# Layer 2's attention mask added on VectorE instead of by matrix products on the transposed scores

## What was changed

VectorE writes a 128x1024 operand in each step of layer 2: the mask row of each query (times the large constant, less the row's smallest mask value), plus that query's rounded maximum of each head. This takes the place of the broadcast maximum in the eight subtracting products. The mask products on T and the mask copies in another layout go. The mask products on S stay, and now stand ahead of the transposed scores.

```diff
-        mask_g = ph.sb("mask_g", [P, PART, TK])
-        lowest_g = ph.sb("lowest_g", [P, PART])
...
-                for g in range(PART):
-                    sp.dma_start(mask_g[32 * g:32 * g + 32, :, :], A["mask"].rearrange("(i r) k -> r i k", i=PART)).then_inc(mask_in, 16)
...
-                ch(v.tensor_reduce(lowest_g[:], mask_g[:], AX.X, ALU.min))
-                ch(v.tensor_tensor(C.mask2_less[:, :, 0:TK], mask_g[:], lowest_g[:].unsqueeze(2).to_broadcast([P, PART, TK]),
-                                   ALU.subtract))
+                ch(v.tensor_scalar(C.mask2_far[:, 0:TK], mask_f[:], lowest[:], BIG * LIFT * LIFT, ALU.subtract, ALU.mult))
...
+            level = [ph.sb(f"level{i}", [P, 2, PART, P], BF16) for i in range(2)]
...
-                def mask_shifted(half, gg, i):
-                    ...
-                def mask(u, ahead, here):
-                    ...
+                def mask(u):
+
+                    apart(pe, C)
                     for i in range(PART):
                         for gg in range(2):
+                            last = mask_scores(u % 2, gg, i)
+                    last.then_inc(scores, 1)
...
                 def less_tops(n, u):
 
-                    pe.wait_ge(maxed, STEPS * n + u + 1)
+                    pe.wait_ge(levelled if masked == "mask" else maxed, STEPS * n + u + 1)
                     apart(pe, C)
                     for gg in range(2):
                         for j in range(PART):
-                            last = t.matmul(T[:, gg, j * P:(j + 1) * P], top[u % 2][:, gg, j:j + 1].to_broadcast([P, P]),
-                                            C.neg_ident[:], start=False, stop=j == PART - 1)
+                            far = level[u % 2][:, gg, j, :] if masked == "mask" else top[u % 2][:, gg, j:j + 1].to_broadcast([P, P])
+                            last = t.matmul(T[:, gg, j * P:(j + 1) * P], far, C.neg_ident[:], start=False, stop=j == PART - 1)
...
                             scores_of(0, 1 - par)
+                        if masked == "mask" and (u + 1 < STEPS or not last_group):
+                            mask(u + 1)
                         shifted_scores(n, u, par)
-                        if masked == "mask":
-                            mask(u, u + 1 < STEPS or not last_group, True)
                         less_tops(n, u)
...
                     v.tensor_reduce(top[u % 2][:], S[:, :, 0:GK].rearrange("p g (j k) -> p g j k", j=PART), AX.X, ALU.max)\
                         .then_inc(maxed, 1)
+                    if masked == "mask":
+                        level_of(n, u)
+
+                def level_of(n, u):
+
+                    dve.wait_ge(maxed, STEPS * n + u + 1)
+                    apart(dve, C)
+                    v.tensor_tensor(level[u % 2][:].rearrange("p g j k -> p (g j) k"),
+                                    C.mask2_far[:].unsqueeze(1).to_broadcast([P, 2 * PART, P]),
+                                    top[u % 2][:].rearrange("p g j -> p (g j)").unsqueeze(2).to_broadcast([P, 2 * PART, P]), ALU.add)\
+                        .then_inc(levelled, 1)
```

More of the change, by code:

```diff
@@ L229, in _ @@
                 ch(nc.gpsimd.memset(ones[:], 1.0))
-                ch(nc.gpsimd.memset(C.mask2_less[:, :, TK:], 0.0))
+                ch(nc.gpsimd.memset(C.mask2_far[:, TK:], 0.0))
                 ch(nc.gpsimd.memset(mask_copies[:], 0.0))
@@ L259, in _ @@
                 ch(v.tensor_tensor(C.lens[:], lens[:], len0[:], ALU.max))
-                dve.wait_ge(mask_in, 16 * (1 + PART))
+                dve.wait_ge(mask_in, 16)
                 ch(v.tensor_reduce(lowest[:], mask_f[:], AX.X, ALU.min))
@@ L392, in attention @@
             key0 = ph.sb("key0", [P, GB])
+        if masked == "mask":
+            level = [ph.sb(f"level{i}", [P, 2, PART, P], BF16) for i in range(2)]
+            levelled = ph.sem("levelled")
         ns = norm_sems(ph)
@@ L556, in _ @@
                 if masked == "mask":
-                    mask(-1, True, False)
+                    mask(0)
                 def group(n, par, first, last_group):
@@ L1823, in program @@
         C.neg_big = sb("neg_big", [P, P], BF16)
-        C.mask2_less = sb("mask2_less", [P, PART, P], BF16)
+        C.mask2_far = sb("mask2_far", [P, P], BF16)
         C.mask2_turned = sb("mask2_turned", [P, PART, P], BF16)
```

## The program it belongs to

```python
qh, kh, vh = (_split_heads(t) for t in (q @ wq + bq, k @ wk + bk, v @ wv + bv))
logits = jnp.einsum('bhqd,bhkd->bhqk', qh, kh) * inv_sqrt_dk
logits = logits + mask * -1000000000.0          # mask: 1 x 1 x 128 x 120, of 0 and 1
attn = jax.nn.softmax(logits, axis=-1)
out = jnp.einsum('bhqk,bhkd->bhqd', attn, vh)
```

## Baseline

| | |
|---|---|
| median of 3 runs | 2589.93 us (2584.98 to 2593.31) |
| profiled execution: its own time, span | 2586.11 us, 2584.4 us |
| busy: TensorE, VectorE, ScalarE, GpSimd | 84%, 68%, 64%, 25% |
| mean granted TensorE clock | 0.924 of full speed |
| layer 2's mask products on T | 1685.9 to 2027.1 us of the span |

### One profiled run, no edit

One profiled execution on the slowest core, in us unless ns is written; L12 is line 12 of the kernel. 1 busy time (PEld: TensorE's weight loads), 2 busy tenths in 40 slices (PEclk: granted clock), 3 DMA queues, 4 the chain that ended last, 5 costly groups with the idle time before them and its releaser, 6 DMA issues. The chain is left out here.

```text
span 2584.4 us, 88350 instructions
## 1 busy us (share of the span) xinstructions
PE 2181.2 (84%) x33817; PEld 1611.8 (62%) x33819; DVE 1770.1 (68%) x3809; ACT 1654.4 (64%) x2424; POOL 634.6 (25%) x692
## 2 busy tenths in 40 slices
PE   2899997999999999997999835499899676999976
PEld 1677764776666666774777612267677564777755
DVE  5677776776767666774777778655555585677778
ACT  1667667888787787884666536655556563777742
POOL 2333330000000000004434212433333155343415
PEclk7899998999999999997999966589999897999989
DMA  5111111000000000001111000011111000111101
GB/s 210 56 51 47 47 48 34 2 2 2 2 1 2 2 2 2 2 1 49 57 55 63 33 0 1 13 53 51 51 49 53 2 0 21 61 55 55 63 14 53
DMA packets 79590, 88.10 MB, mean 34 GB/s; under 512 B 9584, under 2 KB 75120, under 8 KB 78320
## 3 DMA queue, kind: packets, MB, share of 16 engines
q1 hardware_dynamic: 79344, 84.40, 9.4%
HBM read 15.16 MB, written 4.19 MB: 7 GB/s over the span
## 5 line engine op out<-in xcount | busy, mean ns | idle before, releaser
L702 DVE TENSOR_REDUCE att_top<-bank 128x8 bf16<-128x960 f32 x512 | 591.2, 1155 | 418.7 <-PE bank L419 258.5
L646 ACT ACTIVATE att_probs<-bank 120x1024 f32<-120x1024 f32 x384 | 393.2, 1024 | 256.0 <-PE bank L480 256.0
L1105 DVE SCALAR_TENSOR_TENSOR moe_h_part<-moe_hid,moe_h_part 128x1024 f16<-128x1024 f32 x256 | 311.5, 1224 | 213.8 <-ACT moe_h_part L1021 213.3
L959 PEld LDWEIGHTS bank<-moe_w_part,moe_h_part 128*128 128x128 f16 x6144 | 356.8, 98 | 60.6 <-DVE moe_h_part L1105 29.6
L959 PE MATMUL bank<-moe_w_part,moe_h_part 128*128 128x128 f16 x6144 | 370.8, 220 | 26.2 <-DVE moe_h_part L1105 22.5
L1012 ACT ACTIVATE moe_hid<-bank 128x512 f32<-128x512 f32 x512 | 295.7, 595 | 125.1 <-PE bank L948 119.0
L948 PE MATMUL bank<-moe_x_part,moe_w_part 128*128 128x512 f16 x1536 | 361.1, 385 | 14.5 <-issue 13.1
L480 PE MATMUL bank<-neg_ident,att_top 128*128 128x128 bf16 x4096 | 323.2, 223 | 0.0
L494 PE MATMUL bank<-att_probs,att_v_pad 120*32 120x128 f32 x8192 | 280.8, 278 | 2.6 <-issue 1.7
L1021 ACT ACTIVATE moe_h_part<-moe_hid 128x1024 f16<-128x1024 f32 x256 | 270.1, 1055 | 4.1
L480 PEld LDWEIGHTS bank<-neg_ident,att_top 128*128 128x128 bf16 x4096 | 234.5, 99 | 54.5 <-issue 2.9
(11 more groups left out here) (223 smaller groups left out, 3396.8 us busy)
## 6 DMA issues: line engine op xcount, KB each, us to landing
att_q_stack<-att_q_part SPq DMA_DIRECT2D x256, 128.0 KB, 2.1
att_k_stack<-att_k_part SPq DMA_DIRECT2D x256, 120.0 KB, 2.1
x_res<-in_x SPq DMA_DIRECT2D x4, 1024.0 KB, 8.3
out<-x_res SPq DMA_DIRECT2D x16, 256.0 KB, 2.0
ctxT<-in_ctx SPq DMA_DIRECT2D x2, 1920.0 KB, 22.0
pack_sb<-in_pack SPq DMA_DIRECT2D x1, 2123.0 KB, 15.9
w_sb<-in_w SPq DMA_DIRECT2D x1, 2048.0 KB, 28.4
moe_w<-in_w SPq DMA_DIRECT2D x8, 256.0 KB, 4.1
```

The lines of the kernel that those rows point to most:

```text
L646: last = a.activation(o, i, ACT.Exp, scale=LIFT ** -2)
L702: v.tensor_reduce(top[u % 2][:], S[:, :, 0:GK].rearrange("p g (j k) -> p g j k", j=PART), AX.X, ALU.max)\
L959: last = t.matmul(Y[e % 2][:, b * D:(b + 1) * D], h_part[e % 2][:, h, c, b * P:(b + 1) * P], w2_part[:, e, w, c, :], start=c == 0 and k == ...
L1105: return v.scalar_tensor_tensor(out=out, in0=full, scalar=lift, in1=hi, op0=ALU.mult, op1=ALU.subtract)
```

## Expected

VectorE was to become layer 2's limit: 2.83 us of work, waits of 0.05 and 0.05 and 0.1 for GpSimd make 3.03 us a step, 0.33 more, 42 us in 128 steps, less about 1 us setup: 2631 us (2606 to 2662).

## Measured

Slower: a run takes 2.4% more time than it did.

The changed kernel takes 2649.72 us (median of 4 runs, 2647.57 to 2651.42) against 2588.45 us before (the three runs of the table above and a fourth): 2.35% slower, ratio 1.0235, 95% interval 1.0216 to 1.0254. The span of the profiled execution grew by 63.3 us, from 2584.4 to 2647.7, and all but about a microsecond of that lies in layer 2's attention: its first scores come at about 1683 us in both, and its last subtracting products at about 2028 us before and 2090 us after.

A forecast was written before the change was run, and what follows sets the result against it.

The forecast's parts named there:

- row maximum: VectorE's maximum in each layer-2 attention step, put at 1.16 us.
- all other work: VectorE's work per layer-2 step besides maximum and addition, put at 0.46 us from the stretch before the change.
- idle until the maximum's result is there: VectorE's new addition waits for the maximum's end, put at about 0.05 us a step.
- idle without scores from TensorE: On even steps the next scores come late behind the weighting products, perhaps another 0.05 us.
- The addition's length: VectorE's new add of 1024 elements per partition, estimated at 1.21 us, with no faster rate for 2-byte types.
- at twice the rate: Strongest opposite case: 2-byte addition takes 0.65 us, TensorE sets the step, about 2558 us; no separate chance given.
- The bare step: VectorE's layer-2 step: 2.83 us of maximum, addition and other work, plus about 0.05 us waiting for the maximum.
- GpSimd stretches the addition: GpSimd's work seems to stretch VectorE's addition, as both operands lie in SBUF; put at 0.1 us a step.
- the shorter setup: Setup loses four mask transfers and two short VectorE operations, saving about 1 us.
- The removed products in VectorE's shadow: VectorE becomes the limit in layer 2, so TensorE's eight saved mask products a step do not shorten it.
- their worth elsewhere: Eight mask products: 0.40 us busy time a step; step shorter by some 0.25 us if TensorE set it.

## Review

### Why the prediction was right, and which term of its sum was too small

The prediction gave 2631 us, between 2606 and 2662; the change took the kernel from 2588.45 to 2649.72 us. The direction and the mechanism were right; the size, 42 us where 61 came, was a third too small, and the part of the sum that did come out did so partly by luck.

**The main cause** is the time that the new addition holds VectorE: it makes each of layer 2's 128 steps 0.53 us longer than it is without the addition. With the addition taken out of the changed kernel it took 2581.5 us; with the addition made but read by nobody 2648.2; and the kernel before, with nothing removed and the addition put in, took 2651.6 us, the changed kernel's time. VectorE had room in the step before: it waited for TensorE 120.6 us in 111 steps, 1.09 us each. But the addition takes 1.32 us and the idle time ahead of it 0.16, and so VectorE sets the step. Against the kernel before the loss is 0.48 us a step, since the rest of the change gives 8 us back.

**The sum, term by term.** The prediction added up one step of VectorE. Between 1700 and 2000 us of the changed kernel 94 steps fall in 300 us, 3.19 us each. VectorE's time in such a step, in us:

| | predicted | measured |
|---|---|---|
| row maximum | 1.16 | 1.14 |
| addition, with the stretch by GpSimd | 1.21 + 0.10 | 1.32 |
| all other work | 0.46 | 0.35 |
| idle until the maximum's result is there | 0.05 | 0.16 |
| idle without scores from TensorE | 0.05 | 0.21 |
| step | 3.03 | 3.19 |

**The addition's length: right.** The prediction put 1.21 us on 1024 elements, from adds of 512 and 256 elements, and no faster rate for 2-byte types since one operand repeats a single element. It took 1.226 us in the median; at twice the rate it would have taken 0.65 us by the prediction's own estimate. The Trainium skill, "Vector Engine (DVE) Microarchitecture Reference", section "Performance modes — why throughput varies by op and dtype", lists a two-source operation with 2-byte operands, one of which is one element read 16 times, as run in its slowest mode, of one result a cycle. The trace agrees: with one element read 128 times, the addition took the time to be expected of a 4-byte one, from 684 ns for 512 elements and 420 for 256.

**The bare step: the right number by luck.** The prediction's maximum, addition, other work and wait for the maximum make 2.88 us, and two steps in the middle of a group take 5.78 us, 2.89 each. But two of these terms were off, and cancel. The addition starts 0.16 us after the maximum's end, and not 0.05. And the other work takes 0.35 us a step, and not 0.46. The 0.46 was what the kernel before spent on neither the maximum nor the wait for TensorE, with 0.03 us of short idle gaps in it. There the maximum had to wait in every step; in the changed kernel its scores are there, and it starts about 0.08 us before the operation ahead of it has ended (at 1857.79 us, when that one ends at 1857.87), so the same operations hold VectorE for less. The 0.05 us that were put on late scores in every second step did not occur in the middle of a group: there VectorE never waits for scores.

**GpSimd stretches the addition: the mechanism right, the size a guess that came true.** The prediction put 0.10 us on it. It had seen an add of 128 elements with both operands in SBUF take 484 ns where one with TensorE's result took 287, but did not work the 0.10 out from that; the mean is 1.323 us over a median of 1.226. With four of GpSimd's operations in layer 2 cut to 4 columns a row, the mean addition fell to 1.252 us and the time by 12.4 us, while the same cut in the kernel before left it as it was (ratio 1.0003, 0.9986 to 1.0019). The Trainium skill, "SBUF — State Buffer", section "Who interferes with whom", says that a VectorE operation with two inputs in SBUF contends with a GpSimd operation that reads SBUF, that the port they share is an exclusive lock, and that the order in which they are issued decides which is blocked. The trace agrees on which is held: a GpSimd multiplication that began 0.01 us behind an addition took 2.12 us instead of 1.04, and an addition that began 0.28 us into a GpSimd operation took 1.84 instead of 1.23.

**The step that failed: the sum left out the pauses between groups.** The prediction compared its sum of VectorE's time, 3.03 us, in which VectorE is almost never without scores, with the mean step of before, 2.70 us. But that mean holds pauses which no VectorE work fills. In the middle of a group the kernel before took 4.91 us for two steps, 2.46 a step; between two groups, once in 16 steps, it took far longer. Its maxima:

```profile
1845.17 1.16 DVE L702 TENSOR_REDUCE att_top<-bank 128x8 bf16<-128x960 f32 x1 [1.18 <-PE bank L443]
...
1847.55 1.16 DVE L702 TENSOR_REDUCE att_top<-bank 128x8 bf16<-128x960 f32 x1 [0.53 <-PE bank L443]
...
1850.08 1.16 DVE L702 TENSOR_REDUCE att_top<-bank 128x8 bf16<-128x960 f32 x1 [1.18 <-PE bank L443]
...
1855.08 1.16 DVE L702 TENSOR_REDUCE att_top<-bank 128x8 bf16<-128x960 f32 x1 [1.26 <-PE bank L443]
...
1860.76 1.16 DVE L702 TENSOR_REDUCE att_top<-bank 128x8 bf16<-128x960 f32 x1 [3.84 <-PE bank L443]
```

Most of the other 0.24 us of the mean come there, where TensorE issues nothing for about 3 us. That is so in both kernels, five times in the stretch of 300 us (3.01 to 3.46 us before, 2.87 to 3.30 after). One of these pauses on TensorE, before and then after:

```profile
1859.99 0.33 PE L419 MATMUL bank<-att_k_stack,att_q_stack 32*128 32x120 f16 x6 [3.42 <-issue]
```

```profile
1889.36 0.39 PE L416 MATMUL bank<-att_k_stack,att_q_stack 32*128 32x120 f16 x8 [3.17 <-issue]
```

In the changed kernel VectorE then has no scores for the next two maxima:

```profile
1890.00 1.16 DVE L688 TENSOR_REDUCE att_top<-bank 128x8 bf16<-128x960 f32 x1 [2.25 <-PE bank L440]
...
1894.40 1.16 DVE L688 TENSOR_REDUCE att_top<-bank 128x8 bf16<-128x960 f32 x1 [1.66 <-PE bank L440]
```

Five such pairs are all of VectorE's 20.1 us without scores in 94 steps, 0.21 us a step where the prediction had 0.05. With the bare step and the longer additions that makes 2.89 + 0.10 + 0.21 = 3.20 us, and 3.19 was measured. The stretch holds all five pauses of the layer, but not all its steps: over the whole layer VectorE waited 22.6 us for scores after the first, 0.18 us a step. That is 0.13 us more than the prediction put on late scores, some 16 us in 128 steps, and most of the 19 us by which it fell short. What stops TensorE at those points was not tried and stays open. The 1 us that the shorter setup was to save is too small for these runs to show.

**The removed products in VectorE's shadow: right; their worth elsewhere: too large.** For the eight mask products a step that the change removes, the prediction counted 0.40 us of busy time a step, and a step about 0.25 us shorter if TensorE set it. With the addition taken out of the changed kernel VectorE waits for TensorE again, and the kernel took 8 us less than the one before: 0.07 us a step by the medians, 0.09 in the profiled executions (2.61 us against 2.70). The new order of the products is in that figure too. With the addition in place they were worth nothing: the kernel before plus the addition took the changed kernel's time.

### What to carry to other kernels

Before work is moved to an engine that has room, add up the whole step on that engine: the new operation at full length, the idle time between it and the operation it reads, and its share of the waits that both versions have between groups. Take the step of before from its middle as well as from its mean; only the waits in the middle are room to fill. Small products that overlap with others can be worth much less than their busy time: here taking away 0.40 us of busy time a step, with a new order of the rest, gave 0.07 to 0.09 us, and nothing once VectorE set the step.

### What the runs showed of the hardware

- The addition, which reads the maximum right ahead of it, started 0.16 us after the maximum's end. Behind the same maximum in the kernel before, a reciprocal that does not read it started 0.08 us before its end (the maximum at 1845.17 for 1.16 us, the reciprocal at 1846.25). The dependence costs 0.24 us here, a fifth of the addition's own length. It is not the same for every pair: the multiplication that reads the reciprocal started 0.03 us after that one's end (1857.10 for 0.25 us, then 1857.38).
- The interference of VectorE and GpSimd goes both ways: in the changed kernel the multiplication of 128x512 on GpSimd took 1677 ns in the mean of a stretch, and its copy of 128x480 1137 ns, against 1040 and 584 before. Cut to 4 columns a row, the copy still took 748 ns in the mean beside the additions, and 197 ns in the kernel before: its time there is mostly waiting. The loss that shows in the kernel's time is VectorE's part.
